# The neighbour product of a graph layer moved from behind the row sums into the spread of the edge rows, one block of 128 nodes a turn

### Which function is being tuned?

```python
edge_index = jnp.stack([src, dst])          # edge_row = src, edge_col = dst
def _L0_gnn_ref(x, edge_row, edge_col, edge_weight, weight, bias):
    gathered = edge_weight[:, None] * x[edge_col]
    neigh = jax.ops.segment_sum(gathered, edge_row, num_segments=N_NODES)
    w_self, w_neigh = (weight[:D_IN], weight[D_IN:])
    return x @ w_self + neigh @ w_neigh + bias
x = x + _L0_gnn_ref(_layernorm(x, axis=-1), src, dst, edge_weight, L0_gnn_weight, L0_gnn_bias)
...
```

### Which lines change?

The sum over edges and the product with `w_neigh` are both linear, so the product is moved ahead of the spread: each normalised block is multiplied with `w_neigh` in the spread, two turns ahead of its use, and the product is what is split into three parts and spread. The tiles are taken from last to first. The split leaves `edges`; in the spread ScalarE makes two of the parts (`high`, `middle`) and VectorE the differences (`part`, `low`). Both halves of the weight are loaded in `edges`. In the row sums the transposes and the product go; GpSimd adds the sum to x; ScalarE marks six of nine windows of a turn instead of three, and VectorE three at the head of its turn instead of six. Loop changes and declarations are left out here.

```diff
 # edges, ScalarE
-            for b in range(NB + 2):
-                if b < NB:
-                    a.activation(c.xn[:, b, :], c.x[:, b, :], ACT.Identity, bias=shift[:, b:b + 1],
-                                 scale=rs[:, b:b + 1]).then_inc(norm_done, 1)
-                if 1 <= b <= NB:
-                    a.wait_ge(norm_done, b)
-                    a.copy(c.xs[:, b - 1, 0, :], c.xn[:, b - 1, :]).then_inc(hi_done, 1)
-                if b >= 2:
-                    a.wait_ge(rest_done, b - 1)
-                    a.copy(c.xs[:, b - 2, 1, :], rest[:, b % 2, :]).then_inc(mid_done, 1)
+            for b in range(NB):
+                a.activation(c.xn[:, b, :], c.x[:, b, :], ACT.Identity, bias=shift[:, b:b + 1], scale=rs[:, b:b + 1])
...
 # spread_rows, VectorE
+            def part(k):
+                b = block_of(v, reg, k)
+                v.wait_ge(hi_done, k + 1)
+                v.tensor_tensor(rest[:, :], psY[:, 0:D], flat(c.xs[:, b, 0, :]), ALU.subtract).then_inc(rest_done, 1)
+
+            def take(k):
+                x = flat(c.x[:, bass.ds(v.snap(reg, min_val=0, max_val=NB - 1), 1), :])
+                v.wait_ge(own, k + 1)
+                v.tensor_tensor(x, psO[:, 0:D], x, ALU.add).then_inc(taken, 1)
+
+            def low(k):
+                b = bass.ds(v.snap(reg, min_val=0, max_val=NB - 1), 1)
+                v.wait_ge(mid_done, k + 1)
+                v.tensor_tensor(flat(c.xs[:, b, 2, :]), rest[:, :], flat(c.xs[:, b, 1, :]), ALU.subtract).then_inc(low_done, 1)
...
-                    if j == U // 2 and not first:
-                        take(i - 1)
+                    if first and j == 1:
+                        part(0)
+                        low(0)
+                    if first and j == 3:
+                        take(0)
+                    if first and j == 9:
+                        part(1)
+                    if first and j == 11:
+                        low(1)
+                        take(1)
+                    if j == (13 if first else 11) and has(i):
+                        part(i + 2)
+                    if j == U - 1 and has(i):
+                        low(i + 2)
+                        take(i + 2)
...
 # spread_rows, TensorE
+            def rows_in(k):
+                t.wait_ge(picked, k + 1)
+                t.wait_ge(xT_done, k + 1)
+                for q in range(KC):
+                    ins = t.transpose(psX[:, q * P:(q + 1) * P], xin[:, q * P:(q + 1) * P], c.ident[:, :])
+                ins.then_inc(xturned, 1)
+
+            def products(k):
+                t.wait_ge(xT_done, k + 2)
+                t.wait_ge(rest_done, k + 1)
+                for q in range(KC):
+                    ins = t.matmul(psY[:, 0:D], xT[:, q * P:(q + 1) * P], c.wn[:, q, :], start=(q == 0), stop=(q == KC - 1))
+                ins.then_inc(neigh, 1)
+                t.wait_ge(taken, k + 1)
+                for q in range(KC):
+                    t.matmul(psO[:, 0:D], xT[:, q * P:(q + 1) * P], c.ws[:, q, :], start=(q == 0), stop=False)
+                t.matmul(psO[:, 0:D], c.ones[0:1, :], c.wb[:, :], start=False, stop=True).then_inc(own, 1)
...
+                        t.load(regs, c.blkno[0][0:1, bass.ds(i * (-U) + (NT - U), U)])
+                        t.wait_ge(low_done, 1 if first else min(i + 2, NB) if isinstance(i, int) else i + 2)
+                    if first and h == 4:
+                        rows_in(1)
+                    if first and h == 6:
+                        products(1)
+                    if h == (10 if first else 2) and has(i):
+                        rows_in(i + 2)
+                    if h == (12 if first else 6) and has(i):
+                        products(i + 2)
...
+            t.sem_inc(rest_done, 1)
+            t.wait_ge(c.w_in, 48)
+            rows_in(0)
+            products(0)
+            turns_of(t, turn)
...
 # spread_rows, ScalarE
+            def pick(k):
+                b = block_of(a, reg, k)
+                if not (isinstance(k, int) and k == 0):
+                    a.wait_ge(xturned, k)
+                a.copy(xin[:, :], flat(c.xn[:, b, :])).then_inc(picked, 1)
+
+            def lift(k):
+                a.wait_ge(xturned, k + 1)
+                if not (isinstance(k, int) and k == 0):
+                    a.wait_ge(own, k)
+                a.copy(xT[:, :], psX[:, 0:D]).then_inc(xT_done, 1)
+
+            def high(k):
+                b = bass.ds(a.snap(reg, min_val=0, max_val=NB - 1), 1)
+                a.wait_ge(neigh, k + 1)
+                a.copy(flat(c.xs[:, b, 0, :]), psY[:, 0:D]).then_inc(hi_done, 1)
+
+            def middle(k):
+                b = bass.ds(a.snap(reg, min_val=0, max_val=NB - 1), 1)
+                a.wait_ge(rest_done, k + 2)
+                a.copy(flat(c.xs[:, b, 1, :]), rest[:, :]).then_inc(mid_done, 1)
...
+                    if first and h == 6:
+                        high(1)
+                    if first and h == 8:
+                        middle(1)
+                    if h == (8 if first else 0):
+                        pick(i + 2)
+                    elif h == (10 if first else 4):
+                        lift(i + 2)
+                    elif h == (12 if first else 8):
+                        high(i + 2)
+                    elif h == (14 if first else 12):
+                        middle(i + 2)
...
 # row sums, GpSimd
             def pick(i):
                 b = block_of(g, ahead, i)
                 g.wait_ge(added, R * i)
-                g.wait_ge(turned, i)
                 tick(g, ticks)
                 g.tensor_tensor(nin[:, :], flat(c.agg[:, b, 0:D]), flat(c.agg[:, b, D:2 * D]), ALU.add).then_inc(picked, 1)
+                g.wait_ge(picked, i)
+                x = flat(c.x[:, b, :])
+                g.tensor_tensor(x, nin[:, :], x, ALU.add).then_inc(new, 1)
...
 # row sums, TensorE
-
-            def network(i, j):
-                if j == 3:
-                    if isinstance(i, int) and i == 1:
-                        t.wait_ge(w_in, 16)
-                    t.wait_ge(picked, i)
-                    t.wait_ge(nT_done, i)
-                    for k in range(KC):
-                        ins = t.transpose(psT[:, k * P:(k + 1) * P], nin[:, k * P:(k + 1) * P], c.ident[:, :])
-                    ins.then_inc(turned, 1)
-                elif j == 5:
-                    t.wait_ge(nT_done, i + 1)
-                    t.wait_ge(new, i)
-                    for k in range(KC):
-                        ins = t.matmul(psO[:, 0:D], nT[:, k * P:(k + 1) * P], wn[:, k, :], start=(k == 0), stop=(k == KC - 1))
-                    ins.then_inc(down, 1)
...
 # row sums, ScalarE
-            def lift(i):
-                a.wait_ge(turned, i + 1)
-                a.copy(nT[:, :], psT[:, 0:D]).then_inc(nT_done, 1)
...
-            mark(0, 0)
-            mark(1, 1)
-            lift(1)
-            mark(2, 0)
+            for i in range(2):
+                mark(i, i, 0)
+                mark(i, i, T)
+            mark(2, 0, 0)
+            mark(2, 0, T)
             with a.Fori(0, (turns - 3) // 2) as k:
                 for q in range(2):
-                    lift(2 * k + 2 + q)
+                    mark(2 * k + 3 + q, 1 - q, 0)
                     norm(2 * k + 1 + q)
-                    mark(2 * k + 3 + q, 1 - q)
-            for i in (turns - 1, turns):
-                lift(i)
-                norm(i - 1)
-            norm(turns)
+                    mark(2 * k + 3 + q, 1 - q, T)
+            for i in range(turns - 2, turns + 1):
+                norm(i)
...
 # row sums, VectorE
-                v.wait_ge(down, i)
-                v.tensor_tensor(x, psO[:, 0:D], x, ALU.add).then_inc(new, 1)
-                v.wait_ge(new, i + 1)
+                v.wait_ge(new, i)
                 tick(v, ticks)
                 v.bn_stats(st[:, :], x).then_inc(st_done, 1)
                 v.wait_ge(st_done, i)
...
-                mark(i, p, T)
-                for j in range(T):
+                mark(i, p, M)
+                for j in range(M):
                     add(i, j)
                 if not (isinstance(i, int) and i < 2):
                     finish(i - 1)
-                mark(i, p, 2 * T)
-                for j in range(T, 2 * T):
-                    add(i, j)
                 if not first:
                     measure(i)
```

More of the change, by code:

```diff
@@ L136, in _, with edges @@
             v.tensor_scalar(c.partrow[:, :], c.ones[:, :], c.part[:, 0:1], None, ALU.mult)
-def edges(nc, sh, c, dram, src, dst, weight, x):
+def edges(nc, sh, c, dram, src, dst, weight, x, w0, b0):
     NB, EP, PP, NT, D = sh.NB, sh.EP, sh.PP, sh.NT, sh.D
@@ L184, in edges @@
                  "totals", "meta_done", "cols", "past_done", "spread", "ranked", "nearer", "tallied", "begun", "capped", "fell", "befores",
-                 "step", "recs", "copied", "stored", "st_done", "mv_done", "sd_done", "shifted", "norm_done", "hi_done",
-                 "rest_done", "mid_done", "low_done", "scanned", "next_in")
```

(157 more changed lines are left out.)

23 lines of the change are left out of this document (3 added, 20 removed).

### What did one profiled run look like?

How to read it: one execution, slowest core, us unless ns; L and a number is a source line. 1 busy time by engine, 2 the same in 40 slices (tenths; PEclk the granted TensorE clock), 3 DMA queues, 4 the chain that set the end, 5 groups by cost and what they waited for, 6 DMA issues and landing times. The chain is left out here.

```text
span 2686.6 us, 52466 instructions
## 1 busy us (share of the span) xinstructions
PE 2301.1 (86%) x10555; PEld 1573.5 (59%) x10556; DVE 1213.2 (45%) x3505; ACT 1089.8 (41%) x3063; POOL 1510.2 (56%) x1581
## 2 busy tenths in 40 slices
PE   6677878885999599698898986899999985999998
PEld 2344444444888488466666664344444444999997
DVE  7443343333666223444444442555666645222222
ACT  6555555552444256212222222344554533333332
POOL 2677777774222111377777774766777742444443
PEclk7677676666999799789999998998999997999999
DMA  2233333335887100334344345777777766221221
GB/s 61 68 101 101 99 102 101 105 105 176 255 251 220 40 13 16 114 114 121 116 119 119 116 120 109 227 237 248 220 216 216 218 149 197 36 36 31 35 36 25
DMA packets 221462, 334.97 MB, mean 125 GB/s; under 512 B 100785, under 2 KB 131077, under 8 KB 221274
## 3 DMA queue, kind: packets, MB, share of 16 engines
q0 software_dynamic: 83968, 228.83, 30.1%
q1 hardware_dynamic: 137174, 105.07, 13.4%
q10 hardware_dynamic: 260, 0.40, 0.1%
HBM read 258.97 MB, written 79.45 MB: 126 GB/s over the span
## 5 line engine op out<-in xcount | busy, mean ns | idle before, releaser
L1411 POOL DMA_INDIRECT g_grows<-table,g_idx x832 | 786.8, 946 | 332.6 <-issue 198.6
L1423 PE MATMUL g_psA<-g_grows,g_hot 128*128 128x256 f32 (+1 forms) x1664 | 674.1, 518 | 120.3 <-DMA g_grows<-table,g_idx 88.9
L1423 PEld LDWEIGHTS g_psA<-g_grows,g_hot 128*128 128x128 f32 x1664 | 290.1, 197 | 384.6 <-issue 167.5
L701 POOL DMA_INDIRECT spread_rows<-pay,placei x416 | 404.7, 973 | 139.7 <-issue 93.5
L1466 DVE TENSOR_TENSOR e<-g_psA,e 128x512 f32 x416 | 287.8, 692 | 205.0 <-PE g_psA L1423 155.9
L589 DVE TENSOR_SCALAR hot<-row,base,rec_w 128x128 bf16<-128x128 f32 x416 | 149.1, 358 | 321.0 <-DMA spread_rows<-pay,placei 302.4
L1466 DVE TENSOR_TENSOR xn<-g_psA,xn 128x256 f32 x416 | 176.2, 424 | 255.9 <-PE g_psA L1423 228.8
L631 PE MATMUL psG<-e,hotT 128*128 x1248 | 274.0, 366 | 16.2 <-ACT pay L676 1.9
L2233 POOL DMA_INDIRECT out_dram<-e_y,token_to x56 | 129.2, 2308 | 217.0 <-DVE e_y L2204 215.0
L676 ACT ACTIVATE pay<-psG,rec_w 128x256 f32<-128x256 f32 x416 | 197.0, 475 | 114.5 <-PE psG L631 93.7
L2173 ACT ACTIVATE e_hT<-e_psH,eb 128x128 f32<-128x128 f32 x448 | 128.1, 369 | 256.3 <-PE e_psH L2121 256.3
(11 more groups left out here) (342 smaller groups left out, 3129.2 us busy)
## 6 DMA issues: line engine op xcount, KB each, us to landing
r_rows<-spread_rows SPq DMA_DIRECT2D x225, 257.0 KB, 3.4
e<-in_L_ffn_W_dram SPq DMA_DIRECT2D x16, 1024.0 KB
g_grows<-table,g_idx POOLq DMA_INDIRECT x832, 3.5
rec_w<-records SPq DMA_DIRECT2D x416, 2.0 KB
spread_rows<-pay,placei POOLq DMA_INDIRECT x416
table<-g_out SPq DMA_DIRECT2D x25, 256.0 KB
tokens<-g_pay SPq DMA_DIRECT2D x25, 128.0 KB
x<-in_x_dram SPq DMA_DIRECT2D x1, 3072.0 KB
```

The source lines that it names most:

```text
L701: g.indirect_dma_start(dram.spread, bass.IndirectOffsetOnAxis(ap=place[:, j:j + 1], axis=0), pay[:, j, :], None, bounds_check=sh.E - 1, oo ...
L1411: g.indirect_dma_start(m.rows[:, j, :], None, m.table, bass.IndirectOffsetOnAxis(ap=m.idx[:, j:j + 1], axis=0)).then_inc(m.row_in[j], 16)
L1423: t.matmul(m.psA[:, j % m.B, 0:m.F], m.hot[:, j, :], m.rows[:, j, :], start=True, stop=True).then_inc(m.summed, 1)
```

### What were the times without the change?

| what | value |
|---|---|
| median of 3 runs | 2684.92 us (2672.55 to 2687.22) |
| the profiled execution: time, span | 2688.53 us, 2686.6 us |
| busy TensorE, VectorE, ScalarE, GpSimd | 2301.1, 1213.2, 1089.8, 1510.2 us |
| mean granted TensorE clock | 0.886 |
| GpSimd's writes of the spread (L701) | 416, 404.7 us busy, 973 ns each |

### Faster or slower?

Change in run time: -1.3%.

The kernel with the change took 2650.26 us (median of 4 runs, 2646.92 to 2650.50), beside 2686.07 us before (now 4 runs, one more than stood in the table ahead); the ratio is 0.9869, 95% interval 0.9854 to 0.9883. That is 35.8 us less where 28 had been forecast; 2657 was predicted, with a range of 2636 to 2680.

The account below looks back on a forecast made before the run. GpSimd was taken to pace the spread and TensorE to limit the row sums: 2684.9 - 31 (row sums) - 2 (tail) + 5 (first spread turn) = 2657 us, 8 times in 10 between 2636 and 2680.

Parts of the forecast that it names:

- The row sums are bound by TensorE: Row sums: TensorE, busy 193.9 of 200 us, is the limit, at about 9.4 us a turn.
- The load on memory: Row sums: transfers run at 253 GB/s at share 0.82; some 290 GB/s should still fit, though barely; no chance given.
- 1.25 us a turn, about 31 us: Row sums: removed transposes and product passes, 1.07 us a turn, plus part of 0.67 us issue gaps, over 25 turns.
- ScalarE has room, to about 70%: Row sums: ScalarE, 42% busy, marks three more windows and loses a copy, rising to about 70%.
- The tail, 2 us: End of the row sums: 2 us more gained at the tail.
- The neighbour product hides behind GpSimd's lead in the spread: Spread: about 1.3 us more TensorE work a turn of 20.4 us hides behind GpSimd's 13.5 us lead, ten tiles.
- 5 us for the first turn: Spread's first turn: no lead exists yet and two more blocks must pass, so 5 us are added.
- Nothing gained in the stages ahead: Ahead of the spread: ScalarE loses 50 copies but records must be stored; 2 us gained at most, counted as none.
- The way to the other side: Spread: VectorE's waits for ScalarE's halves stretch turns by some 2 us, 50 in all, about 2707 us; slower: chance 0.10.

### Why was the prediction right, and where its sizes were off?

The main cause: the row sums ran at TensorE's rate, and the change took TensorE work out of them. That stage became 35.7 us shorter (245.6 to 209.9 us from the first row load to the last block sum), as much as the 35.8 us gained in the whole. Putting the same number of TensorE passes a turn back, with no wait and no use for their results, cost 22.8 us of the stage and left the kernel at 2677.1 us; most of the rest is time in which TensorE waited for VectorE's one-hots, 6.1 to 8.3 us by two other runs and some 4 by the traces.

- *The row sums are bound by TensorE.* Right, and the mechanism of the forecast. It was busy 193.9 of 200 us before and 159.7 of 160 after. The load on memory was the rival: the transfers' share rose from 0.82 to 0.91 at 298 GB/s, and this still fitted, as the prediction said it barely would. TensorE stayed the limit: with its passes put back the stage grew and the transfers' share fell to 0.85.
- *1.25 us a turn, about 31 us.* The mechanism was right, the size low: 1.46 us a turn were measured. The forecast took the passes at their weight-load pitch, 1.07 us, and a part of the issue gaps. The passes put back measured 0.95 us a turn in the changed kernel, and 1.04 where the old share of the one-hots was put back too. The mis-sized part is the rest: the prediction treated the new share of the one-hots (ScalarE marks six windows of a turn instead of three, VectorE three instead of six) as a move to engines with room, worth nothing by itself. With the old share put back alone, the stage took 6.1 us more, and with the passes back as well 8.3 more than with the passes only: 0.25 to 0.33 us a turn. VectorE made the one-hots of windows 3 to 5 at the head of its turn, and TensorE stopped some 0.5 us for them in most turns. Both put back gave 241.0 of 245.6 us. The last 4.6 us no run put back; by the traces they too are TensorE waiting, 4.1 us in 160 for VectorE's one-hots before and 0.2 with both edits. Which link of the old chain behind a block's sum (transposes, copy, product, addition) made VectorE late there stays open.
- *ScalarE has room, to about 70%.* The room was there, the share was not: ScalarE was busy 124.3 of 160 us, 78%.
- *The tail, 2 us.* Right: 2.1 us by the two profiles. The five kernels without the old chain behind a block's sum took 27.3 to 28.0 us there, the one before 29.9 in its single profile.
- *The neighbour product hides behind GpSimd's lead in the spread.* Right in the steady turns: 189 tiles in 240 us after, 188 before, and still 188 with the product computed twice. The lead at the end, from ScalarE's last scaling to the end of GpSimd's last write, was 14.0 us, as against 13.5.
- *5 us for the first turn.* Too much: the spread's writes took 1.2 us more from first to last (531.36 as against 530.13 us), and 1.4 to 2.9 more in the three other kernels with the same spread. With the product doubled they took 5.3 us more than with one, and three of the four writes by which that kernel fell behind are missing before 180 us, so the place was right. Another 1.2 us came in a place the forecast did not name, between the last write and the first row load (6.7 us before, 7.9 after and 7.9 to 8.0 in the other kernels); no run shows why.
- *Nothing gained in the stages ahead.* As a net, nearly so. The first load of records in the spread came 2.6 us earlier (92.61 to 90.03 us), but the first block now has to pass its copy, turn, product and split before the first tile: from 88.91 to 94.94 us in the timeline. The first write came 0.45 us earlier.
- *The way to the other side: VectorE waits for ScalarE inside its turn, uses up the lead and stretches each spread turn by 2 us.* The waits came, the loss did not. The tile view of the product's PSUM lists what ended the idle time in front of the instructions that use it, VectorE's subtraction first (us, times):

```profile
  ACT e L739: 64.9, 24
```

64.9 us in 24 waits, 2.7 us a turn. In exchange VectorE waited 195.8 us for the landing of earlier writes instead of 302.4: it had been idle anyway, and GpSimd's pace did not change (189 tiles in 240 us).

Taken together the forecast had 31 us in the row sums, 2 at their end and 5 lost in the spread; measured were 35.7, 2.1 and, up to the first row load, 2.0 lost. The two errors (4.7 us too little gained, 3.0 too much lost) point the same way, so nothing cancelled by luck: the time came out 7 us below the predicted one and inside the range.

### What carries over to other kernels?

Here, work moved out of a stage that one engine filled was gained at about that engine's own pitch for it (0.95 to 1.04 us a turn, where the weight loads had shown 1.07), and it cost little where it went, because another engine paced that stage with a lead. Read the lead as the time between the end of the last producer and the end of the pacing engine (13.5 us here), and count the first turns apart, where the lead has still to grow. Look also at which small waits in front of the limiting engine go with a rearrangement: here they were 6.1 to 8.3 of the 35.7 us, and by the traces most of another 4.6. An edit that puts back only the work, with no waits and no use, tells work from waits.

### What did the runs show of the hardware?

VectorE ran faster where GpSimd had nothing to do. Between 45 and 82 us GpSimd made differences of 128x256 blocks before (busy 29.6 of 37 us) and is silent after. The same VectorE instructions took (count, then busy us, mean ns), before:

```profile
L297 DVE SCALAR_TENSOR_TENSOR e_near<-e_psR,e_first,e_near 125x400 f32<-125x400 f32 x17 | 10.4, 627 | 8.3 <-PE e_psR L402 8.3
...
L376 DVE TENSOR_TENSOR e_falls<-e_dk 125x400 f32<-125x400 int32 x1 | 1.0, 993 | 0.0
...
L366 DVE TENSOR_SCALAR skip<-e_lenf,part 128x416 f32<-128x416 f32 x1 | 0.9, 853 | 0.0
```

After:

```profile
L288 DVE SCALAR_TENSOR_TENSOR e_near<-e_psR,e_first,e_near 125x400 f32<-125x400 f32 x17 | 10.5, 628 | 9.1 <-PE e_psR L393 9.1
...
L367 DVE TENSOR_TENSOR e_falls<-e_dk 125x400 f32<-125x400 int32 x1 | 0.6, 557 | 0.0
...
L357 DVE TENSOR_SCALAR skip<-e_lenf,part 128x416 f32<-128x416 f32 x1 | 0.4, 435 | 0.0
```

The comparison of two operands in SBUF fell from 993 to 557 ns and the one that makes `skip` from 853 to 435, while the one that takes its first operand from PSUM stayed at 627 and 628. The records were stored 1.6 us earlier (79.18 to 77.59 us); these savings go that way, but no run ties it to them alone. The Trainium skill, "SBUF — State Buffer", section "Who interferes with whom", says that a VectorE instruction with two SBUF inputs contends with a GpSimd instruction that reads SBUF, and that VectorE's two-port modes contend with GpSimd too. The comparison agrees with the first. `skip` is made by an instruction of a kind that the same page of the Trainium skill lets enter a two-port mode; that it ran in one is not shown. The one with an operand in PSUM has a single SBUF tensor input and did not change.

More TensorE work in the spread ran at a higher granted clock. With one neighbour product a turn a pass of it took 500 ns on the mean, with two 390 ns (groups by line, 180 to 420 us, one product and then two):

```profile
L671 PE MATMUL s_psY<-wn,s_xT 128*128 128x256 f32 x47 | 17.1, 500 | 0.0
```

```profile
L672 PE MATMUL s_psY<-wn,s_xT 128*128 128x256 f32 x96 | 23.7, 390 | 0.0
```

The mean granted clock of that stretch was 0.70 before the change, 0.73 with one product and 0.84 with two, and TensorE was busy 190.6, 189.5 and 188.3 us of 240 although it did more each time: the stretch mixes the levels of 1.2 and 2.4 GHz, and with the added passes more of it ran at the upper one. So passes added here and priced at the slow rows of the kernel before (634 ns on the mean for one of the product with `w_self`) would have been overpriced.
